# Side work of the tokens' split in two pieces, its low parts one tile later, A rounded first, and the mask waited for by the scores

### Which function is being tuned?

```python
x = x + attn(layernorm(x))            # layer 0: 16 heads of 128, causal
x = x + cross_attn(layernorm(x), ctx) # 32 query heads over 8 key/value heads
x = x + ffn(layernorm(x))             # gated, with an attention that modulates the gate:
#   attn = attention(rmsnorm(h, ln1_w));  mod = 0.1 * tanh(attn @ A)
#   gate = silu(h2 @ W_in.T + mod * (h2 @ A) @ B),   h2 = rmsnorm(h, ln2_w)
x = x + memory_attn(layernorm(x))     # layer 1: convolution, decayed running sums
x = x + self_cross_attn(rmsnorm(layernorm(x)), ctx)   # causal, rotary
x = x + ffn(layernorm(x))             # gelu, weights given as 4-bit codes
```

### Which lines change?

Four edits that do not depend on each other. In `split_tokens` the low part of a tile is issued one tile later (t - 3 instead of t - 2), and the side work is called twice, with a piece number: the first array after tile 3, the second after tile 9. In the third stage's weights block ACT rounds `a2` ahead of the six weights instead of behind them. In `attention16` PE waits for the mask just ahead of the first scores instead of at the start of its list. No instruction is added or taken away.

```diff
@@ split_tokens
-                if t >= 2:
-                    low(t - 2)
+                if t >= 3:
+                    low(t - 3)
+            low(NT - 3)
             low(NT - 2)
             low(NT - 1)
...
-                if high_beside and t == 8:
-                    high_beside(act)
+                if high_beside and t in (3, 9):
+                    high_beside(act, t // 9)
@@ stage_L0_attention
-        def high_weights(act):
-            act.wait_ge(w_in[0], 48)
-            nc.scalar.activation(w_parts[:, 0, 0, :, :], w_raw[:, 0, :, :], ACT.Copy).then_inc(w_high, 1)
-            act.wait_ge(wv_in, 32)
-            nc.scalar.activation(wv_parts[:, 0, :, :, :], wv_raw[:, :, :, :], ACT.Copy).then_inc(wv_high, 1)
+        def high_weights(act, piece):
+            if piece == 0:
+                act.wait_ge(w_in[0], 48)
+                nc.scalar.activation(w_parts[:, 0, 0, :, :], w_raw[:, 0, :, :], ACT.Copy).then_inc(w_high, 1)
+            else:
+                act.wait_ge(wv_in, 32)
+                nc.scalar.activation(wv_parts[:, 0, :, :, :], wv_raw[:, :, :, :], ACT.Copy).then_inc(wv_high, 1)
@@ attention16
         def _(pe):
-            pe.wait_ge(masks, 2)
             if not own:
                 keep_busy()
...
                 wait(pe, shifted, i)
+                if i == 0:
+                    pe.wait_ge(masks, 2)
                 for j in range(4):
@@ stage_L0_ffn
                 act.wait_ge(stored.arrived, 16 * (FFN_PIECES + 1))
+                act.wait_ge(a2_done, NC)
+                nc.scalar.activation(a2_parts[:, 0, :, :], a2[:, :, :], ACT.Copy).then_inc(a2_high, 1)
                 for n, dst in (("wq", "q_parts"), ("wk", "k_parts"), ("wv", "v_parts")):
...
-                act.wait_ge(a2_done, NC)
-                nc.scalar.activation(a2_parts[:, 0, :, :], a2[:, :, :], ACT.Copy).then_inc(a2_high, 1)
                 act.wait_ge(stored.b_in, 48)
@@ stage_L1_attention
-            def high_weights(act):
-                act.wait_ge(w_in, LOADS)
-                for w, parts in ((w_mem, mem_parts), (w_q, q_parts)):
-                    nc.scalar.activation(parts[:, 0, :, :], w[:, :, :], ACT.Copy).then_inc(part_done, 1)
+            def high_weights(act, piece):
+                if piece == 0:
+                    act.wait_ge(w_in, LOADS)
+                w, parts = ((w_mem, mem_parts), (w_q, q_parts))[piece]
+                nc.scalar.activation(parts[:, 0, :, :], w[:, :, :], ACT.Copy).then_inc(part_done, 1)
```

### Where does the old version spend its time?

One profiled execution on the slowest core, in us unless ns is written; L12 is line 12 of the kernel. 1 busy time (PEld: TensorE's weight loads), 2 busy tenths in 40 slices (PEclk: granted clock), 3 DMA queues, 4 the chain that ended last, 5 costly groups with the idle time before them and its releaser, 6 DMA issues. The chain is left out here.

```text
span 1758.8 us, 37012 instructions
## 1 busy us (share of the span) xinstructions
PE 1589.2 (90%) x14664; PEld 1283.0 (73%) x14664; DVE 1088.3 (62%) x1734; ACT 863.8 (49%) x1466; POOL 672.6 (38%) x527
## 2 busy tenths in 40 slices
PE   6999999999997887799999797899997898999998
PEld 4888888888885665687788564566664675888887
DVE  5767777677777888566442468999994564111111
ACT  3545555555453565555422346666672674222222
POOL 0121211211212662531432255999994430233332
PEclk9999999999998998899999799999998897999999
DMA  3011111011112300000102020000000900000000
GB/s 104 16 64 52 43 63 59 33 63 60 39 56 83 104 2 26 8 12 11 40 1 105 23 69 1 1 2 1 2 1 26 358 17 1 1 13 9 4 12 12
DMA packets 72351, 70.26 MB, mean 40 GB/s; under 512 B 24816, under 2 KB 64368, under 8 KB 71840
## 3 DMA queue, kind: packets, MB, share of 16 engines
q1 hardware_dynamic: 72224, 68.46, 12.1%
HBM read 46.03 MB, written 19.27 MB: 37 GB/s over the span
## 5 line engine op out<-in xcount | busy, mean ns | idle before, releaser
L662 POOL TENSOR_TENSOR s_w_parts<-s_w_raw,s_w_parts 128x768 fp32r<-128x768 f32 x15 | 27.8, 1855 | 402.8 <-ACT s_w_parts L612 402.8
L1484 DVE TENSOR_TENSOR s6f_hid<-s6f_act_sb,s6f_u_ps 128x512 f32<-128x512 f32 x64 | 44.0, 688 | 219.5 <-PE s6f_u_ps L1435 219.5
L1507 POOL TENSOR_TENSOR s6f_hid_parts<-s6f_hid,s6f_hid_parts 128x512 fp32r<-128x512 f32 x64 | 82.7, 1293 | 225.9 <-ACT s6f_hid_parts L1473 225.9
L2223 POOL TENSOR_TENSOR s4b_with_q<-s4b_with_q 128x1024 f32<-128x1024 f32 x64 | 150.9, 2381 | 0.4 <-DVE s4b_with_q L2178 0.4
L2178 DVE TENSOR_TENSOR s4b_with_q<-s4b_c_ps,s_q_rows 128x2048 f32<-128x2048 f32 x64 | 146.1, 2284 | 1.2 <-PE s4b_c_ps L2317 1.2
L595 PE MATMUL s_o_ps<-s_w_parts,s_zT 128*128 128x256 f32 x768 | 110.1, 293 | 4.2 <-DVE x_rows L698 4.1
L536 PE MATMUL s_v_ps<-s_wv_parts,s_xnT 128*128 128x256 f32 x768 | 104.8, 286 | 8.2 <-ACT s_v L641 6.8
L1473 ACT ACTIVATE s6f_hid_parts<-s6f_hid 128x512 fp32r<-128x512 f32 x64 | 40.5, 633 | 145.0 <-PE s6f_o_ps L1455 140.8
L536 PEld LDWEIGHTS s_v_ps<-s_wv_parts,s_xnT 128*128 128x128 f32 x768 | 97.2, 191 | 13.8 <-ACT s_v L641 10.0
L1455 PEld LDWEIGHTS s6f_o_ps<-s6w_parts,s6f_hid_parts 128*128 128x128 f32 x768 | 99.1, 188 | 6.6 <-issue 1.0
L595 PEld LDWEIGHTS s_o_ps<-s_w_parts,s_zT 128*128 128x128 f32 x768 | 96.8, 192 | 8.8 <-issue 4.5
(11 more groups left out here) (333 smaller groups left out, 3994.6 us busy)
## 6 DMA issues: line engine op xcount, KB each, us to landing
stored_weights<-s1q_halves SPq DMA_DIRECT2D x16, 768.0 KB, 3.7
s6w_parts<-stored_weights SPq DMA_DIRECT2D x32, 384.0 KB, 7.8
s1q_packed<-in_codes SPq DMA_DIRECT2D x8, 384.0 KB, 4.4
s1q_scale<-in_scale_rows SPq DMA_DIRECT2D x8, 384.0 KB, 4.9
s3p_raw<-in_ffn_pieces SPq DMA_DIRECT2D x8, 384.0 KB, 9.1
early_values<-s_vbd SPq DMA_DIRECT2D x1, 2176.0 KB, 12.3
s_vbd<-early_values SPq DMA_DIRECT2D x4, 544.0 KB, 7.5
x_rows<-in_x SPq DMA_DIRECT2D x4, 512.0 KB, 5.7
```

The costliest lines, as they stand in the source:

```text
L662: nc.gpsimd.tensor_tensor(w_parts[:, slot, 1, :, :], w_raw[:, slot, :, :], w_parts[:, slot, 0, :, :], ALU.subtract).then_inc(w_low, 1)
L1484: nc.vector.tensor_tensor(hid[:, f % 2, :], act_sb[:, f % 2, :], u_ps[:, f % 2, :], ALU.mult) \
L1507: nc.gpsimd.tensor_tensor(hid_parts[:, f % 2, 1, :], hid[:, f % 2, :], hid_parts[:, f % 2, 0, :], ALU.subtract).then_inc(low_done, 1)
L2223: nc.gpsimd.tensor_tensor(with_q[:, half, :, 0, :, n_, :], with_q[:, half, :, 0, :, n_, :], with_q[:, half, :, 1, :, 1 - n_, :], op).then_ ...
```

### What were the times without the change?

| what | value |
|---|---|
| median of 3 runs | 1762.19 us (1759.6 to 1762.84) |
| the profiled execution | 1760.59 us |
| its span, first to last instruction | 1758.8 us |
| PE busy | 1589.2 us, 90% |
| DVE busy | 1088.3 us, 62% |
| ACT busy | 863.8 us, 49% |
| POOL busy | 672.6 us, 38% |
| mean granted clock of PE | 0.967 of full speed |

### Faster or slower?

New time over old: 0.9959, so close to no change.

| kernel | runs | median us (lowest to highest) | ratio to before, 95% interval |
|---|---|---|---|
| before, timed beside it | 8 | 1760.16 (1759.6 to 1763.11) | |
| changed | 8 | 1755.17 (1750.39 to 1756.3) | 0.9959 [0.9947, 0.9971] |

The changed kernel is faster by 5.0 us in the median, 0.28%; the ratio of 0.9959 means 0.41%, and the means of the eight runs each (1760.96 and 1754.05 us) differ by 6.9 us. Its profiled execution took 1752.43 us with a span of 1750.6, 8.2 us less than that of before. PE's busy time fell by 4.3 us against the earlier trace rows although its work is the same: its mean granted clock was 0.971 of full speed instead of 0.967.

The account below looks back on a forecast made before the run. PE is busy 90% of the span, so gains come only where another engine's chain ends a block. 0.65 + 0.65 + 0.55 + 1.1 + 1.2 + 1.6 = 5.75 us off 1760.59 gives 1754.8, adjusted to 1755.6; range 1751 to 1761.

Parts of the forecast that it names:

- The lower end of the range: 1751 us, said to take in 3.2 us between runs and 0.2 us more in each of stages 1 and 4.
- Low parts later: In the four token splits, a fourth `xn` fits DVE's idle 0.55 us: gain 0.65 us in each.
- Side work in pieces: Splits of stages 1 and 4: POOL's subtractions each hold up an `xn`; stages gain 0.55 and 1.1 us, later low parts included.
- So the cut frees ACT: Splits of stages 1 and 4: cutting the side work frees ACT, but POOL's two subtractions each hold up the next `xn`.
- chance of phase: Splits with side work: a POOL subtraction costs between its whole length and that less one tile (0.65 us).
- the rival of pieces at full cost: Both subtractions cost full length in stages 1 and 4, losing 1.1 us in each: 1757.8 us; chance 10%.
- A first: Stage 3's weights block: rounding A ahead of six weights starts PE's 24 products 1.20 us earlier; 0 if POOL's clearing interferes.
- Mask: Start of stage 3's attention: PE begins its queries 1.59 us earlier and the block moves as a whole; 1.6 us taken.
- the rival that something behind the queries holds it: Stage 3's attention: ACT's copies or the values' transfers hold the stage, losing 1.6 us: 1757.2 us; chance 10%.
- Stage 5: Mask edit there: only a filler product comes earlier, PE's next work waits for a transfer: gain 0.
- Clock: Rival in PE-bound work: more time at the lower granted clock, 15 us more giving 1763.1 us; chance 5%.

Follow-up runs that it names:

- the lag alone: Kernel before with only the low parts issued one tile later, side work still in one piece after tile 8: 1758.6 us, 0.9988 of before.
- the experiment with a reading POOL: Changed kernel with half of POOL's clearing of `m_rows` done as x minus x: A's subtraction took 1.52 us instead of 0.43; one execution.
- the repeat: The changed kernel unaltered, timed again on another chip: 1753.63 us, 0.9957 of before.
- A first alone: Kernel before with only ACT's rounding of `a2` moved ahead of the six weights: 1759.77 us, 0.9994 of before.
- the kernel with the subtractions moved: Changed kernel, but DVE subtracts the larger side-work array mid-split and POOL the smaller after the last `xn`: 1750.13 us, 0.9937 of before.
- two pieces alone: Kernel before with only the side work cut in two, after tiles 3 and 9: 1762.29 us, 1.0006 of before.

### Why was the prediction right, and which step of it was not?

- **Total:** 1755.6 forecast, 1755.17 measured, and 5.75 us as the sum, against 5.63 in the blocks. The single terms are less right than the sum, and that the total lies within 0.4 us is in part luck: the changed kernel's eight runs spread from 1750.39 to 1756.3, and the gain is 5.0 us by the medians and 6.9 by the means. The lower end of the range is not the sum that is named for it: 1755.6 less 0.4 and 3.2 is 1752.0, not 1751.
- **Low parts later:** 0.65 in each plain split; 0.67 and 0.65 measured. The idle 0.55 took in the fourth `xn` and the tail stayed.
- **Side work in pieces:** its price was right piece by piece: 1.3, 0.7, 0.75 and 1.75 to 2.05 us forecast, 1.30, 0.61, 0.76 and 2.05 measured. POOL began 0.03 us ahead of the `xn` in the last one, and the gain in stage 4 so was 0.90, not 1.1. Stage 1 gave 0.66 for 0.55. Piece 0 of stage 4 began 2.75 us after the first `xn` (989.22), where 2.8 was forecast: its loads had landed.
- **The step that failed** is "So the cut frees ACT". Only the whole was set against the order of before, never against the lag alone. The lag by itself frees ACT: in one piece of 1.45 and 1.73 us, not only "0.65 us of ACT's side work at a time". While POOL holds up an `xn`, ACT catches up, so one stall covers the other. The cut gives 0.2 us alone, 0 with the lag in stage 1, and costs 0.36 in stage 4. The first of POOL's subtractions there costs 0.76 either way; the second costs 2.05 with the cut and 1.69 without, because it begins 0.03 us ahead of an `xn` instead of 0.45. Where it falls against the `xn` is chance of phase, as the prediction said. This is the part that the rival of pieces at full cost pointed to, though in a smaller size.
- **A first:** 1.11 for 1.20. The clearing did not hold up the subtraction; the experiment with a reading POOL shows that the kind of POOL's instruction decides. The two lines that stood behind a clearing are of other kinds.
- **Mask:** 1.64 for 1.6, carried on to the feed-forward; the rival that something behind the queries holds it is refuted. Stage 5: 0, as forecast.
- **Clock:** the rival had it as a loss only. In the profiled pair it gave about 2 us more, of which 1.1 belongs to the one execution of before. In the repeat it took about half a microsecond, and A first alone lost about half of its 1.1 us to it. The mean over 13 runs of the changed kernel on two chips, 1753.9, lies 6.9 below the 35 of before (1760.9), 1.3 more than the blocks give. The last stage can't be credited with that, as three kernels with the split of before are as short there; where the 1.3 us comes from stays open.

### What carries over to other kernels?

A lag of one more tile in a software pipeline, where a buffer for it is there, was worth more here than spreading side work out, and took away the reason to spread it: try each edit without the other before both are priced. Where another engine's instruction holds up a line, its price depends on how far ahead of that line's next instruction it begins: the same subtraction cost 1.69 us or 2.05. Better than either is to put such work where only instructions run that it doesn't hold up, as behind the last `xn`.

### What was not expected?

- DVE's own subtraction of `q_parts`, in the kernel with the subtractions moved, took 1.22 us. POOL's took 2.35, and held up an `xn` by 2.05. Where DVE is the bound and POOL's work holds it up as here, it is cheaper to let DVE do that work. The 1.13 us expected for it was close; that POOL's price on DVE is higher than the work itself is what the prediction had not looked for.

```profile
989.37 1.22 DVE L1854 TENSOR_TENSOR s4a_q_parts<-s4a_w_q,s4a_q_parts 128x1024 fp32r<-128x1024 f32 x1
```

- Behind the same wait of 2.51 us for the mask PE's granted clock fell inside the queries in two kernels, the lag alone and A first alone (both 8.42 us from clearing to scores), and did not in the kernel before (7.14) and with two pieces alone (7.16). So the wait by itself doesn't decide it; what does, these runs don't show. In all six kernels with the mask at the scores, the scores came 5.48 to 5.50 us behind the clearing.
